# A fused attention kernel: loading the residual x in quarters, sending one head's inverses ahead of weights, and reordering the maxima of the next image's first head

## The edit

Three things are done. The load of `x_mid` becomes four loads of 512 KB, one each in heads 1 to 4, issued right behind the row of maxima for the next head's first half. In the last head, `store_inverses` and `return_inverses` of head 6 are issued ahead of the load of the last projection weights, and ScalarE rounds head 6 one tile sooner, ahead of that tile's piece of the tail. In the prologue the projection of head 1's second half is no longer cut in two, and the maxima 1 to 6 of head 0 come after more of the projections, the last one after all of them.

```diff
 PROLOGUE = (
     ("v", 0), ("v", 1), ("qk", 0, 0), ("qk", 0, 1), ("v", 2), ("qk", 1, 0), ("v", 3), ("max", 0, 0),
-    ("qka", 1, 1), ("max", 0, 1), ("qkb", 1, 1), ("va", 4), ("max", 0, 2), ("vb", 4), ("va", 5), ("max", 0, 3), ("vb", 5),
-    ("va", 6), ("max", 0, 4), ("vb", 6), ("max", 0, 5), ("va", 7), ("max", 0, 6), ("vb", 7),
+    ("qk", 1, 1), ("va", 4), ("max", 0, 1), ("vb", 4), ("va", 5), ("max", 0, 2), ("vb", 5), ("va", 6), ("max", 0, 3), ("vb", 6),
+    ("max", 0, 4), ("va", 7), ("max", 0, 5), ("vb", 7), ("max", 0, 6),
 )
...
             def image(b, image_x, image_out, next_x):
+                def load_x_part(k):
+
+                    if k == 0:
+                        sp.wait_ge(out_done, 16 + b * NH * 16)
+                    else:
+                        sp.wait_ge(mid_loaded, 16 * (b * KT + k))
+                    sp.dma_start(x_mid[:, k, :], image_x[:, k, :]).then_inc(mid_loaded, 16)
+
                 for h in range(HEADS):
...
-                    if h == LAST:
-                        wait_filled(b, ("s", LAST - 1, ST - 1))
-                        load_wp(3)
                     if h:
                         store_inverses(b, h - 1)
                     if h + 2 < HEADS:
                         move_high(b, h + 2, 0)
                     if h:
                         return_inverses(b, h - 1)
+                    if h == LAST:
+                        wait_filled(b, ("s", LAST - 1, ST - 1))
+                        load_wp(3)
                     if h + 2 < HEADS:
                         move_low(b, h + 2, 0)
                         twin_q(b, h + 2, 0)
                     if h < LAST:
                         move_a(b, h, 0)
                         max_row(b, h + 1, 0)
+                    if 0 < h <= KT:
+                        load_x_part(h - 1)
+                    if h < LAST:
                         spread_denominators(b, h, 0)
...
-                    if h == 1:
-                        sp.wait_ge(out_done, 16 + b * NH * 16)
-                        sp.dma_start(x_mid[:], image_x).then_inc(mid_loaded, 16)
...
+                        if h and j == (ST - 2 if h < LAST else ST - 3):
+                            head_hi(h - 1)
                         if h == LAST and j > QT:
                             tail_hi_piece(j - QT - 1)
-                        if h and j == ST - 2:
-                            head_hi(h - 1)
...
                     if what == PROJECT[0]:
-                        dve.wait_ge(mid_loaded, 16 * (b + 1))
+                        dve.wait_ge(mid_loaded, 16 * (b + 1) * KT)
```

More of the change, by code:

```diff
@@ L142, in psum_uses @@
     for what in PROLOGUE:
-        if what[0] not in ("vb", "qkb"):
-            add(({"va": "v", "qka": "qk"}.get(what[0], what[0]), *what[1:]))
+        if what[0] != "vb":
+            add(("v", what[1]) if what[0] == "va" else what)
     add(("s", 0, 0))
@@ L843, in prologue @@
                         split_v(im, what[1], 0)
-                    if what[0] in ("qk", "qkb"):
+                    if what[0] == "qk":
                         split_qk(im, *what[1:])
@@ L1455, in prologue @@
                         project_v(im, what[1], 0, range(KT // 2, KT))
[L1456 to L1460, removed]
+                    if what[0] == "qk":
+                        for k in range(KT):
                             qk_part(im, *what[1:], k)
```

## The computation

```python
xn = group_norm(x, norm_w, norm_b)                      # 32 groups
q, k, v = split(einsum('bchw,oc->bohw', xn, qkv_w))     # 8 heads of 64
attn = softmax(einsum('bct,bcs->bts', q * scale, k * scale))
h = einsum('bts,bcs->bct', attn, v)
x = einsum('bchw,oc->bohw', h, proj_w) + proj_b + x     # layer 0
q = einsum('dc,bcn->bnd', Wq, x) + bq
k = einsum('dc,bcn->bdn', Wq, x) + bq
attention = softmax(einsum('bnd,bdm->bnm', q, k))
v = einsum('ec,bcn->ben', Wv, x) + bv
x = gamma * einsum('bcj,bij->bci', v, attention) + x    # layer 1
```

## The kernel as it stood

| what | value |
|---|---|
| median time | 2895.0 us |
| profiled execution, its own time / its span | 2897.4 us / 2895.6 us |
| TensorE (PE) busy | 2776.5 us, 96% |
| VectorE (DVE) busy | 2178.4 us, 75% |
| ScalarE (ACT) busy | 1706.1 us, 59% |
| GpSimd (POOL) busy | 1303.3 us, 45% |
| chain that ended last | PE 89%, DMA 5%, issue 2%, DVE 2% |
| load of x_mid, 2048 KB, median to landing | 12.7 us |
| row of maxima into w_v, 2 KB, median to landing | 1.9 us |

### Its profile

One profiled execution on the slowest core, in us unless ns is written; L12 is line 12 of the kernel. 1 busy time (PEld: TensorE's weight loads), 2 busy tenths in 40 slices (PEclk: granted clock), 3 DMA queues, 4 the chain that ended last, 5 costly groups with the idle time before them and its releaser, 6 DMA issues.

```text
span 2895.6 us, 35901 instructions
## 1 busy us (share of the span) xinstructions
PE 2776.5 (96%) x11712; PEld 2195.7 (76%) x11712; DVE 2178.4 (75%) x3454; ACT 1706.1 (59%) x2251; POOL 1303.3 (45%) x1031
## 2 busy tenths in 40 slices
PE   5999999999999999999999999999999999999997
PEld 4777787777877788777887778877787777877776
DVE  5778767887778877787767887678776787767875
ACT  3677437774367743776437764477544775457743
POOL 2576016750267502674036740367313772147711
PEclk9999999999999999999999999999999999999999
DMA  8444323433244322443124441354313443134420
GB/s 307 105 103 101 102 73 98 112 82 102 73 106 112 92 84 75 106 121 95 70 80 119 104 125 39 85 131 109 112 44 86 125 112 100 44 92 123 106 59 29
DMA packets 170969, 285.54 MB, mean 99 GB/s; under 512 B 71200, under 2 KB 71328, under 8 KB 167328
## 3 DMA queue, kind: packets, MB, share of 16 engines
q1 hardware_dynamic: 170784, 283.25, 35.5%
HBM read 135.08 MB, written 28.02 MB: 56 GB/s over the span
## 4 chain that ended last, share of the span: by engine, by line
PE 89%; DMA 5%; issue 2%; DVE 2%; SPq 1%; POOL 1%; ACT 1%; POOLq 0%; DVEq 0%; ACTq 0%
PE ps_s L1424 10%; PE ps_s L1425 9%; PE ps_misc L1418 8%; PE ps_acc L1527 7%; PE ps_acc L1487 7%; PE ps_misc L1366 6%; PE ps_misc L1368 6%; PE ps_misc L1367 6%; PE ps_s L1366 4%; PE ps_s L1367 4%; PE ps_s L1368 4%; DMA w_v<-mx 3%; PE ps_acc L1688 2%; PE ps_misc L1688 2%; PE ps_acc L1679 2%
## 5 line engine op out<-in xcount | busy, mean ns | idle before, releaser
L828 ACT ACTIVATE eh<-ps_s 128x1024 fp32r<-128x1024 f32 (+1 forms) x640 | 601.9, 941 | 536.6 <-PE ps_s L1425 532.1
L1088 DVE TENSOR_REDUCE mx_half<-ps_misc 128x1 f32<-128x512 f32 x992 | 681.4, 690 | 263.8 <-PE ps_misc L1418 232.9
L1143 DVE TENSOR_TENSOR el<-ps_s,eh 128x512 fp32r<-128x512 f32 x1024 | 694.5, 682 | 38.9 <-ACT ps_s L831 38.1
L831 ACT ACTIVATE ps_s<-ps_s 128x1024 f32<-128x1024 f32 (+1 forms) x640 | 598.9, 936 | 0.0
L1424 PE MATMUL ps_s<-q_hh,k_hl 128*128 128x512 f32 x896 | 367.0, 410 | 7.7 <-DMA q_lm<-mx 4.6
L1487 PE MATMUL ps_acc<-eh,v_all 128*128 128x512 f32 x896 | 358.5, 400 | 0.0
L1425 PE MATMUL ps_s<-q_lm,k_h 65*128 65x512 f32 x896 | 356.4, 398 | 0.0
L713 POOL TENSOR_TENSOR e_add<-e_add,eh 128x512 f32<-128x512 f32 x224 | 289.0, 1290 | 74.8 <-ACT eh L828 65.7
L713 POOL TENSOR_TENSOR hf<-hf,eh 128x512 f32<-128x512 f32 x224 | 288.9, 1290 | 46.4 <-ACT eh L828 33.8
L1418 PE MATMUL ps_misc<-k_hl,q_hh 128*128 128x512 f32 x736 | 290.7, 404 | 1.4 <-DVE mx_half L1088 1.4
L1527 PE MATMUL ps_acc<-el,v_all 128*66 128x512 f32 x896 | 282.5, 397 | 0.0
(11 more groups left out here) (175 smaller groups left out, 5582.5 us busy)
## 6 DMA issues: line engine op xcount, KB each, us to landing
w_qk<-qk_hl SPq DMA_DIRECT2D x70, 512.0 KB, 4.4
w_v<-v_hl SPq DMA_DIRECT2D x22, 1024.0 KB, 5.5
x_in<-in_x SPq DMA_DIRECT2D x8, 2048.0 KB, 8.1
x_mid<-in_x SPq DMA_DIRECT2D x8, 2048.0 KB, 12.7
out<-x_mid SPq DMA_DIRECT2D x16, 1024.0 KB, 4.3
ha_other<-ha SPq DMA_DIRECT2D x112, 128.0 KB, 3.4
ha<-rden_row SPq DMA_DIRECT2D x112, 128.0 KB, 3.1
k_hl<-q_hh SPq DMA_DIRECT2D x96, 128.0 KB, 2.2
```

The costliest lines, as they stand in the source:

```text
L828: nc.scalar.activation(eh[i % 2][:, 0:width], src, ACT.Exp, scale=scale).then_inc(e_hi, 1)
L831: nc.scalar.activation(src, src, ACT.Exp, scale=scale).then_inc(e_full, 1)
L1088: drain(nc.vector.reduce_max(mx_half[h % 2][:, t, n : n + 1], misc(pair), AX_X), what)
L1143: low = nc.vector.tensor_tensor(el[i % 2][:, c], bank[S[j % 2]][:, c], eh[i % 2][:, c].bitcast(F32), ALU.subtract)
```

## Measured

The kernel now needs 3.0% less time.

The kernel after takes 2809.56 us (median of 4 runs, 2809.13 to 2811.18) against 2895.27 us before (median of 4 runs, 2894.39 to 2902.63). The ratio is 0.970, with a 95% interval of 0.9683 to 0.9716. The forecast was 2800 us, in a range of 2784 to 2835 us.

The account below looks back on a forecast made before the run. TensorE was taken to bound the kernel, with its idle time and the slow clock behind it to save. Terms of 66, 30 and 5.5 us summed to 102 us, thus 2793 us; a few microseconds off gave 2800 us, range 2784 to 2835.

Parts of the forecast that it names:

- term for the load of x: Row of maxima for head 2's second half, held up by the 2 MB load: 5 us wait plus 3.2 us clock, 66 us.
- Head 6: Last head's projection waiting for head 6: rounding a tile earlier covers the 2.1 us wait and 1.7 us clock loss, 30 us.
- the condition that the inverses ahead of the weights make the earlier rounding possible: Last head: inverses issued ahead of the weights should let GpSimd scale head 6 in time for rounding about 3 us earlier.
- Prologue: A maximum waiting for the one before to leave PSUM, 5.5 us; more matmuls now stand between them.
- The forecast's worry: Head 0's first row of maxima comes with less work left behind it: a new short wait, a few microseconds.
- The 7 us that the forecast took off: Allowance, given as a few microseconds, for a new short wait at head 0's first row of maxima: 2793 us became 2800 us.
- The way to the other side: Quarters ahead of query and key moves stop TensorE 2 us plus clock four times per image: 2905 us; slower, chance 0.03.

## Afterwards

### Why the prediction was right, and where its sum was too large

**Main cause: where the load of x stands in the DMA queue.** The prediction said that 2 MB of x, issued ahead of a 2 KB row of maxima, held that row up and stopped TensorE once per image, and that moving the load would save the wait and the slow clock behind it. That was right. With x alone put back as one load at its old place the kernel took 2868.8 us instead of 2809.6 us, and TensorE again waited 38.4 us for that row. In the kernel before, the load landed at 500.4 us in one image and the row, issued 3.5 us behind it, at 501.9 us, after 9.4 us instead of 1.9 us. The Trainium skill says in "DMA: Bandwidth & Descriptors", section "Queues, rings and completion order", that each DMA engine consumes a queue's descriptors in ring order, and that a later one may still finish before an earlier one. The landings in the trace fit both: the small row landed 1.5 us behind the large load ahead of it, while in another image a 128 KB transfer issued 4.8 us behind that load landed 1.2 us ahead of it.

**The quarters were credited wrongly.** The prediction put the gain down to quarters and to their place together. With one load of 2 MB at the new place the kernel took 2808.5 us, the same as with quarters; with quarters at the old place it took 2839.2 us. The place brings the whole gain. Size matters only for a load that stands in the wrong place: there, quarters cost 30 us where the whole load cost 59 us.

**Size of the term for the load of x: 66 us forecast, 60 us measured.** The idle time, 40.6 us, went as forecast. The slow clock behind it was sized by one image, a mean of 0.60 over 8 us, 3.2 us lost; over all eight images the mean ranged from 0.58 to 0.72, 22.1 us together and not 25.6. Short waits for other rows of maxima, later than the start of the execution, grew by 1.7 us in all.

**Head 6: the cause right, the size not, and one condition not needed.** The prediction said that rounding head 6 a tile sooner, about 3 us, would cover a wait of 2.1 us per image. It did: the rounding came 3.4 us sooner in image 1, the 16.7 us of waits went, and with the rounding put back alone the kernel took 2834.1 us. The term was 30 us and measured 24 us, because the clock behind this wait, 0.57 in image 1, by which the term was sized, fell in four of the eight images only: 6.8 us and not 13.6 us. The step that failed is the condition that the inverses ahead of the weights make the earlier rounding possible: head 6's inverse denominators, issued before the last projection weights, were to let GpSimd scale the head in time. With the weights put first again, and the earlier rounding kept, the kernel took 2810.2 us. GpSimd then had the scaled head ready at most 0.5 us ahead of the rounding, and in three images ScalarE waited for it, 0.3 to 1.2 us, but TensorE did not. With the inverses first the head was ready 1.1 to 2.4 us ahead: that edit bought a margin, and no time that can be measured.

**Prologue: 5.5 us forecast, about 4 us measured.** The wait of a maximum for the one before it, 0.7 us per image, went. This part was not run alone; the 4 us are what is left when the stretches of the other two parts are taken off. The forecast's worry, that head 0's first row would come too late with less work behind it, did not come true: only image 0 waited for it, 5.0 us against 4.3 us before, and in the six other runs with the new prologue that wait lay between 3.8 and 7.1 us, so this difference shows nothing.

**The sum.** The three terms came to 102 us and measured 60, 24 and 4 us. About 10 of the 14 us between are clock, from taking one image's loss for all eight (25.6 for 22.1 us, 13.6 for 6.8 us). The 7 us that the forecast took off, for a late first row that did not come, made up by luck for half of this: it said 2800 us, 10 us under the measured time.

**The way to the other side**, a time above that of the kernel before, was that the quarters, ahead of the moves of queries and keys, would stop TensorE four times per image. No wait for those moves longer than 0.3 us is in the trace after; the quarters land in 3.6 us in the median.

### What to carry to other kernels

In a single DMA queue, ask for each small transfer that gates the bottleneck engine which large one was issued ahead of it; issuing the large one just behind a small one, with most of the time to the next deadline left, brought 60 us here, and splitting it brought nothing more. A short wait of the bottleneck is worth its idle time plus the slow clock behind it, but read that clock behind every instance of the wait, as it may follow only some of them. And take the parts of a change one by one: of the two edits to head 6 only the earlier rounding paid, and the other bought a margin that was not needed.

### What the runs showed of the hardware that was not expected

Behind almost equal waits of TensorE, 2.0 to 2.4 us for head 6, the granted clock of the next 4 us was 0.57 or 0.58 in four images and 1.00 in the other four. It was not always the same images: 1, 3, 6 and 7 in the kernel before, but 0, 4, 6 and 7 with the rounding alone put back, where the four means were 0.57 to 0.66.

Behind the longer waits for the row of maxima it fell in all eight. The mean over the next 8 us was lower behind the shorter of them: 0.58 to 0.64 behind the four waits of 4.0 to 4.7 us, and 0.69 to 0.72 behind the four of 5.6 to 6.0 us. The stretch at the lower clock, 0.50, is as long in all eight, 6.8 us. It starts while TensorE still waits, and behind a longer wait less of it is left for the matmuls. Here are images 0 and 1 of the kernel before, whose waits of 5.8 and 4.2 us ended at 148.67 and 502.01 us (columns as in the other stretches):

```profile
146.65:153.40 6.75, 4.73 (x11) 3.40 (x12) 2.90 (x6) 2.46 (x4) 3.82 (x3) 0.50 0.21 42
501.65:508.40 6.75, 6.38 (x15) 4.72 (x16) 3.24 (x6) 3.05 (x4) 4.74 (x4) 0.50 0.39 100
```

One load of 2 MB landed after 8.1 to 8.6 us at its new place, over the eight images, and after 11.2 to 13.9 us at its old place in the kernel before, where in image 1 512 KB of weights were issued 1.2 us ahead of it.
